# Preparing the first rows and the first chunk of W of the feed-forward part inside the last two attention groups, with the adapter block loaded first

### Which function is being tuned?

```python
x = x + autocorrelation(layernorm(x), ctx, ctx)      # FFT correlation per channel, top 12 lags, softmax,
                                                      # shifted sums of ctx, the shift held at the last row
x = x + ffn(layernorm(x))
# ffn(h) = h @ kernel + bias + (h @ A^T) @ B^T + (h @ A_shared^T) @ B_shared^T
#   A = sum_n gate[b, n] * lora_A[n],  B = sum_n gate[b, n] * lora_B[n]   (16 adapters of rank 32)
```

### Which lines change?

1. The tiles that the early work writes (`w_hi0`, `w_lo0`, `xt`, `h`, `h16`, `b_lo`, `vl`, `h_hi0`, `h_lo0`) are placed at fixed addresses over attention tiles that are free by then; `nyq`, `xrow` and `cp` change places for that. W in SBUF is held as four tiles of 512 columns.
2. W is split in another order, first the left half of the columns for all k, then the right half.
3. In the last but one step of attention (b = 7, g = 2) SP also issues `xt` of tiles 0 and 1 and `vl`, and behind the next `wc` load the four loads of chunk 0 of W.
4. In the last step (g = 3) POOL adds `vl` to tile 0, DVE takes its statistics, ACT normalises, rounds and transposes it, and DVE forms the rest, ahead of `add_output`.
5. The waits for the last stores at the end of the block are gone; they stand on SP and ACT further on in the next block.
6. The feed-forward block begins with the adapter block; W of chunk 1 follows, then chunk 2, `brow` and chunk 3. PE's order is as before: `bounds`, `adapter_in`, chunk 0. POOL runs tile 1's first add ahead of tile 0's bias.

```diff
+                    def first_rows_of_x2():
+                        sp.wait_ge(q_spec, 4 * NG)
+                        sp.wait_ge(a_spec, 4 * NG)
+                        sp.wait_ge(row_used, NG - 2 * GPB)
+                        sp.dma_start(xt[:, 0, :], x2_g[0, :, 0, :]).then_inc(s_xt[0], 16)
+                        sp.dma_start(vl[:, :], ctx[0, L - 1, :].partition_broadcast(P)).then_inc(s_vl, 16)
+                        sp.dma_start(xt[:, 1, :], x2_g[0, :, 1, :]).then_inc(s_xt[1], 16)
+
+                    def first_chunk_of_w():
+                        for part in range(2):
+                            ks = slice(part * KT // 2, (part + 1) * KT // 2)
+                            for a, dst in enumerate(("w_hi0", "w_lo0")):
+                                sp.dma_start(early[dst][:, ks, :], w_pair[a, ks, :, 0:512].rearrange("k p o -> p k o")).then_inc(s_w[part], 16)
...
                             load_weights(b, g, 1)
+                            if last and g == GPB - 2:
+                                first_rows_of_x2()
...
                                 load_weights(*ahead(b, g, 1), 0)
+                                if last and g == GPB - 2:
+                                    first_chunk_of_w()
                         sp.wait_ge(out_add, 4 * n + 4)
...
-                    sp.wait_ge(s_st, 16 * NG)
-                    sp.wait_ge(s_wst, 32 * 2 * KT)
-                    sp.wait_ge(s_ab0, 16)
...
+                        if g == GPB - 1:
+                            first_of_x2()
                         step(B - 1, g, g + 2 < GPB, g + 1 < GPB, g + 3 < GPB, False)
...
+                    act.wait_ge(vl_ok, 1)
+                    act.wait_ge(nb_ok, 1)
+                    nc.scalar.activation(h[:, :], xt[:, 0, :], ACT.Identity, bias=nb2[:, 0:1], scale=rs2[:, 0:1]).then_inc(h_ok, 1)
+                    act.wait_ge(h_ok, 1)
+                    act.wait_ge(corr_spec, 4 * NG)
+                    for q in range(2):
+                        if q:
+                            act.wait_ge(s_hh, 16)
+                        nc.scalar.activation(h16[:, :], h[:, q * D // 2:(q + 1) * D // 2], ACT.Copy).then_inc(hi_ok, 1)
+                        act.wait_ge(hi_ok, q + 1)
+                        act.dma_start_transpose(early["h_hi0"][:, q * KT // 2:(q + 1) * KT // 2, :], h16[:, :]).then_inc(s_hh, 16)
+                        act.wait_ge(lo_ok, q + 1)
+                        act.dma_start_transpose(early["h_lo0"][:, q * KT // 2:(q + 1) * KT // 2, :], h_rest[q]).then_inc(s_hl[q], 16)
...
                             weights_rest(b, g, 1)
+                            scale_of_x2()
+                            rest_of_x2()
                         add_output(b, g)
...
-                    load(0, 0)
-                    load_last(0)
+                    sp.wait_ge(s_ab0, 16)
                     sp.dma_start(ab[:, 0::2, :], ab_first).then_inc(s_first, 16)
...
+                    load_w(1, 0)
+                    load_w(1, 1)
+                    sp.wait_ge(s_wst, 32 * 2 * KT)
+                    load_w(2, 0)
+                    load_w(2, 1)
+                    sp.dma_start(brow[:, :], bias.partition_broadcast(P)).then_inc(s_brow, 16)
+                    load_w(3, 0)
+                    load_w(3, 1)
+                    sp.wait_ge(s_st, 16 * NG)
...
-                    for t in range(TT):
-                        prepare(0, t)
+                    add_last(0, 1)
+                    add_bias(0, 0)
+                    add_bias(0, 1)
```

More of the change, by code:

```diff
@@ L128, in build @@
         d_back = sb("d_back", [P, 1])
-        ps = outer.enter_context(nc.psum_tensor("ps", [P, 8, 512], FP32))
+        bn2 = sb("bn2", [P, 4, 6])
+        mv2 = sb("mv2", [P, 2])
+        ve2 = sb("ve2", [P, 1])
+        rp2 = sb("rp2", [P, 1])
+        rs2 = sb("rs2", [P, 1])
+        nb2 = sb("nb2", [P, 1])
+        ps = outer.enter_context(nc.psum_tensor("ps", [P, 8, 512], FP32))
+        early_at = -(-nc.sbuf_base // 32) * 32 + 12288
+        early = {}
+        for name, shape, dt, size in (("w_hi0", [P, KT, 512], FP16, 16384), ("w_lo0", [P, KT, 512], FP16, 16384),
+                                      ("xt", [P, 2, D], FP32, 16384), ("h", [P, D], FP32, 8192), ("h16", [P, D // 2], FP16, 2048),
+                                      ("b_lo", [P, D], FP16, 4096), ("vl", [P, D], FP32, 8192), ("h_hi0", [P, KT, P], FP16, 4096),
+                                      ("h_lo0", [P, KT, P], FP16, 4096)):
+            early[name] = nc.alloc_sbuf_tensor_at(name, shape, dt, offset=early_at)
+            early_at += size
+        xt, h, h16, vl = early["xt"], early["h"], early["h16"], early["vl"]
+        h_rest = [h[:, q * D // 2:(q + 1) * D // 2].bitcast(FP16)[:, 0:D // 2] for q in range(2)]
+        s_st = sem("s_st")
+        s_wst = sem("s_wst")
+        s_ab0 = sem("s_ab0")
+        s_w = [sem(f"s_w{k}") for k in range(8)]
+        s_xt = [sem(f"s_xt{k}") for k in range(2)]
+        s_vl = sem("s_vl")
+        vl_ok = sem("vl_ok")
+        own2 = sem("own2")
+        ve2_ok = sem("ve2_ok")
+        rp_ok = sem("rp_ok")
+        nb_ok = sem("nb_ok")
+        h_ok = sem("h_ok")
+        hi_ok = sem("hi_ok")
+        lo_ok = sem("lo_ok")
+        s_hh = sem("s_hh")
+        s_hl = [sem(f"s_hl{k}") for k in range(2)]
         mid = ExitStack()
@@ L1010, in step @@
                             weights_rest(b, g, 0)
+                        if not lead:
+                            statistics_of_x2()
                         products_even(b, g)
@@ L1197, in _, with add_last @@
                 def _(pool):
[L1198 removed]
+                    def add_last(b, t):
                         n, k = TT * b + t, t % 2
@@ L1294, in adapter_in @@
                             high, rest = (a[:, i, :, :].rearrange("p s r -> p (s r)") for a in (a_hi, a_lo))
-                            nc.tensor.matmul(dst, h_hi[:, k, i, :], high, start=(i == 0), stop=False)
-                            nc.tensor.matmul(dst, h_hi[:, k, i, :], rest, start=False, stop=False)
-                            last = nc.tensor.matmul(dst, h_lo[:, k, i, :], high, start=False, stop=(i == KT - 1))
+                            nc.tensor.matmul(dst, h_hi[k][:, i, :], high, start=(i == 0), stop=False)
+                            nc.tensor.matmul(dst, h_hi[k][:, i, :], rest, start=False, stop=False)
+                            last = nc.tensor.matmul(dst, h_lo[k][:, i, :], high, start=False, stop=(i == KT - 1))
                         last.then_inc(ax_spec, 1)
@@ L1344, in step @@
                         if more:
-                            adapter_in(*nxt)
-                    bounds(0, 0, 0)
+                            adapter_in(*ahead(b, t, 1))
+                    bounds(0, 5, 2 * P)
                     adapter_in(0, 0)
@@ L1446, in read_bound @@
                     def read_bound(b):
-                        col, bank = (2 * P, 5) if later(b, 0) else (0, 0)
                         dve.wait_ge(sc_spec, b + 1)
-                        nc.vector.tensor_reduce(bound[:, :], ps[:, bank, col:col + 4].rearrange("p (a s) -> p a s", s=2), AXX, ALU.add).then_inc(sc_read, 1)
+                        nc.vector.tensor_reduce(bound[:, :], ps[:, 5, 2 * P:2 * P + 4].rearrange("p (a s) -> p a s", s=2), AXX, ALU.add).then_inc(sc_read, 1)
                     def scales(b):
@@ L1493, in step @@
                             adapter(*nxt)
-                    statistics(0, 0)
                     dve.sem_clear(own3)
```

144 lines of the change are left out of this document (73 added, 71 removed).

### What does the profiler show before the change?

How to read it: one execution, slowest core, us unless ns; L and a number is a source line. 1 busy time by engine, 2 the same in 40 slices (tenths; PEclk the granted TensorE clock), 3 DMA queues, 4 the chain that set the end, 5 groups by cost and what they waited for, 6 DMA issues and landing times. The chain is left out here.

```text
span 3186.3 us, 37894 instructions
## 1 busy us (share of the span) xinstructions
PE 3045.5 (96%) x14387; PEld 1642.6 (52%) x14387; DVE 2074.9 (65%) x2735; ACT 1118.8 (35%) x1696; POOL 1688.8 (53%) x759
## 2 busy tenths in 40 slices
PE   5999999999999999999964999999999999999999
PEld 3566566565656656666531444444444444444444
DVE  5899999999979999999963444434443443344322
ACT  4666666665656666555311011011101111011100
POOL 6898898898979889889632112211221122112210
PEclk8999999999999999999986999999999999999999
DMA  6334434344353443433229434344344434434221
GB/s 229 125 107 161 145 137 165 128 147 158 115 185 126 169 165 125 150 131 117 106 81 311 152 104 139 122 132 129 107 134 126 132 109 130 152 106 132 93 77 40
DMA packets 280787, 430.26 MB, mean 135 GB/s; under 512 B 147440, under 2 KB 163952, under 8 KB 265072
## 3 DMA queue, kind: packets, MB, share of 16 engines
q1 hardware_dynamic: 145456, 394.43, 35.6%
q10 hardware_dynamic: 135168, 33.57, 5.7%
HBM read 308.15 MB, written 86.25 MB: 124 GB/s over the span
## 5 line engine op out<-in xcount | busy, mean ns | idle before, releaser
L1314 PE MATMUL ps<-w_hi,h_hi 128*128 128x512 f16 x2048 | 776.8, 379 | 0.5 <-DVE xt L1422 0.4
L1315 PE MATMUL ps<-w_lo,h_hi 128*128 128x512 f16 x2048 | 776.4, 379 | 0.0
L1316 PE MATMUL ps<-w_hi,h_lo 128*128 128x512 f16 x2048 | 776.4, 379 | 0.0
L1202 POOL TENSOR_TENSOR xt<-xt,vl 128x2048 f32<-128x2048 f32 x32 | 144.1, 4503 | 939.4 <-DMA xt<-x_scratch 685.1
L809 PE MATMUL ps<-op,it 128*128 128x512 f32 x1024 | 447.4, 595 | 12.8 <-DVE op L955 12.8
L734 PE MATMUL ps<-wt,fp 128*128 128x512 f16 x1536 | 338.4, 380 | 1.4 <-DVE wt L922 1.4
L1316 PEld LDWEIGHTS ps<-w_hi,h_lo 128*128 128x128 f16 x2048 | 200.4, 98 | 241.8 <-issue 0.3
L1314 PEld LDWEIGHTS ps<-w_hi,h_hi 128*128 128x128 f16 x2048 | 200.6, 98 | 240.4 <-issue 7.5
L809 PEld LDWEIGHTS ps<-op,it 128*128 128x128 f32 x1024 | 195.2, 191 | 247.5 <-issue 230.5
L1315 PEld LDWEIGHTS ps<-w_lo,h_hi 128*128 128x128 f16 x2048 | 200.4, 98 | 230.8 <-issue 0.3
L1246 ACT ACTIVATE axT<-ps 128x128 f16<-128x128 f32 x32 | 8.9, 278 | 682.1 <-PE ps L1321 682.1
(11 more groups left out here) (174 smaller groups left out, 5724.2 us busy)
## 6 DMA issues: line engine op xcount, KB each, us to landing
sg<-lora_ab SPq DMA_DIRECT2D x112, 512.0 KB, 4.8
cg<-ctx SPq DMA_DIRECT2D x32, 1024.0 KB, 5.2
xv<-x SPq DMA_DIRECT2D x32, 1024.0 KB, 5.2
x_scratch<-xv SPq DMA_DIRECT2D x32, 1024.0 KB, 6.3
xt<-x_scratch SPq DMA_DIRECT2D x32, 1024.0 KB, 5.0
out<-xt SPq DMA_DIRECT2D x32, 1024.0 KB, 3.9
xg<-x SPq DMA_DIRECT2D x30, 1024.0 KB, 8.5
xrow<-x SPq DMA_DIRECT2D x24, 1024.0 KB, 5.9
```

The costliest lines, as they stand in the source:

```text
L1202: nc.gpsimd.tensor_tensor(xt[:, k, :], xt[:, k, :], vl[:, :], ALU.add).then_inc(vl_ok, 1)
L1314: nc.tensor.matmul(ps[:, c, :], h_hi[:, k, i, :], w_hi[:, i, cols], start=(i == 0), stop=False)
L1315: nc.tensor.matmul(ps[:, c, :], h_hi[:, k, i, :], w_lo[:, i, cols], start=False, stop=False)
L1316: last = nc.tensor.matmul(ps[:, c, :], h_lo[:, k, i, :], w_hi[:, i, cols], start=False, stop=(i == KT - 1))
```

### What were the times without the change?

| | us |
|---|---|
| median of 3 runs (lowest, highest) | 3188.93 (3187.69, 3189.93) |
| the profiled execution | 3188.06 |
| its span, first to last instruction | 3186.3 |
| attention block, to its last store's issue | 1664.91 |
| last matmul of attention to first matmul of chunk 0 | 1664.16 to 1723.26 |

### What was predicted before the run?

PE was full except in the passage from attention to feed-forward; 34.0 us earlier (8.4 adapter block, 25.6 transposes) less 0.5 for gated sums is 33.5 off 3188.06: 3154.6, median about 3155; range 3147 to 3169.

### What happened to the run time?

New time over old: 0.9894, so faster.

| | us |
|---|---|
| before, median of 4 runs (lowest, highest) | 3189.43 (3187.69, 3189.97) |
| after, median of 4 runs (lowest, highest) | 3155.57 (3152.38, 3157.03) |
| ratio, with its 95% interval | 0.9894 (0.9878 to 0.9909) |
| profiled execution of after, and its span | 3155.11, 3153.3 |
| first W matmul of chunk 0, before and after | 1723.26, 1687.78 |

The kernel is faster by 33.9 us by the medians, and the forecast was 3155. The page of after shows where, in the row that stood in the earlier trace rows: slices 21 and 22 have 7 and 7 tenths in place of 6 and 4; the hole between the two parts is narrower, and no new one stands elsewhere.

The account below looks back on a forecast made before the run.

Parts of the forecast that it names:

- The end of attention: Last attention step: moved tile 0 work uses 2 to 3 of 3.6 us in hand, no slip; slipping had chance 0.14.
- The first leg: Attention's end to first adapter load: without SP's wait for the store's landing, that load goes out 3.8 us earlier.
- The second leg: Adapter block's loading: without `xt` and `vl` ahead, it lands at 1677.9, 8.4 us earlier than before.
- The other two bounds: Adapter block's landing: 3.3 us for a load without company gives 1672.6; 12.85 us under load gives 1682.
- The fourth leg: Tile 0's transposes ahead of the adapter passes: this wait goes if tile 0 is transposed by then, 25.6 us gained.
- W and the gated sums: After chunk 0's start: W has 11 us of cover; the first gated sum comes 1 to 2 us late.
- The stall of 0.5: Tile 1: late gated sums delay the fourth `finish` past its 1.32 us in hand, costing 0.5 us.
- The slow rate behind the upper bound: W loads at 306 GB/s, not 355: W through at 1722 to 1724 and a stall of 3.3 us.
- this rival: Gated sums or last W loads become the bound: PE waits 5 to 8 us at tile 1, 3160 to 3163; chance 0.06.
- The early loads bind attention: SP waits for each early W load's landing, 57 us for four; chunk 0 9 us later, 3197; slower had chance 0.02.

### Why was the prediction right, step by step?

| step | predicted | after |
|---|---|---|
| four early W issues on SP | 7 to 15 us | 6.7, just below |
| last `wc` load | 1645 to 1646 | 1644.73 |
| last W piece on DVE ends | 1651.5 to 1652.5 | 1651.05 |
| last attention addition ends on DVE | 1665 +- 1 | 1664.33 |
| store to first adapter load | 0.8 us | 0.79 |
| `mx` starts | 1677.9 (1672.6 to 1682) | 1676.50 |
| `mx` to the passes | 8.9 us | 8.75 |
| passes, released by | 2.5 us, `a_lo` | 2.53, `a_lo` |
| chunk 0 starts | 1689.3 | 1687.78 |
| first gated sum | 1720 to 1721, stall 0.5 | 1718.99, no stall |
| chunk 0 to the end | 1463 us | 1465.5 (1463.0 in the second profile) |
| profiled execution | 3154.6 | 3155.11 |

- **The end of attention** kept its place. The cover of the last additions was 3.6 us by my sum, of which 2 to 3 were to be used; DVE came to them at 1660.30, where 1662.3 less this execution's lead of 0.5 was still in time. So 1.5 us were left, in this execution. It is less in others: in the changed kernel's second profile, and with the wait for the store put back, all four additions run without an idle gap of their own in DVE's timeline (from 1663.46 and from 1658.13), so next to nothing was left. In all ten profiles the last addition still ends 0.7 us behind PE's last matmul of attention, so the end never slipped. The last `wc` load, 10.5 us later, cost DVE 2.74 us of waiting for ACT, out of that cover.
- **The first leg** was sized right, and the wait put back showed it in the profile (4.57 and 0.79 us), not in the time.
- **The second leg** was 1.4 us too long. The last issue ended at 1669.33, where I had 1669.3; the landing came 7.2 us behind, where I had 8.6, taken from the distance between the landings of `vl` and the block. The other two bounds, 3.3 us (alone) and 12.85 (the old load), would have missed by more. What `xt` and `vl` brought by leaving was not run alone. From the store's issue to `mx` it is 21.41 us in before, 16.56 with the wait put back and 12.14 in after, so some 4.9 us are left for them, where the sum had 4.6.
- **The fourth leg** went whole, 29.55 us of wait for `h_lo` in the earlier trace rows and none in after. The run with tile 0 prepared late shows that nothing else made it go.
- **W and the gated sums**: the first sum came 31.2 us behind chunk 0's start, for 29.6 before, so it is 1.6 us late as forecast, and the fourth `finish` has 0.29 us in hand for 1.32. The stall of 0.5 did not come, by that margin. The slow rate behind the upper bound does not come out of the trace: from 1686.3 to 1746 a window of before has 345 GB/s and not 306. At 345 the W loads come through within 1.1 us of where 355 has them, so the 3.3 us of stall in that bound had no row behind them. The run with chunk 0 of W late shows this rival with its price, 10.1 us of waits and 3.8 by the clock.
- **Two terms were missing** and small: the waits for the fourth `finish` in later tiles (2.2 us in one profile and 0.7 in the other, where before had 0.4) and the slow first matmuls, 0.4 us more than before. They offset the earlier start, so that the sum came out nearer to the time than its steps would have it: chunk 0 was 1.5 us early, and the rest of the span 2.5 long. That 3154.6 lies within 0.5 us of 3155.11 is to that extent luck.
- **The early loads bind attention** was the rival on the slower side. SP's four issues took 6.7 us and not 57: SP did not wait for a landing.

### What carries over to other kernels?

When a barrier stands between two parts, look which transfers behind it are small but come in series with bulk loads: a transpose or a load of 256 KB took two to four and a half times its time there, and moving it ahead of the bulk is worth more than moving the bulk. Moving a part of the bulk loads ahead of the barrier shows nothing at the first use and can still be worth its bytes further on: here at tile 1, some 13 to 16 us for 4 MB. And before taking a wait off the compute engine, ask when the last transfer of the passage is through: once that sets the end, as in the runs with chunk 0 first, reordering compute only moves the wait, and there a wait split in two also paid twice for the clock.

### What was not expected of the hardware?

- **Waits that leave PE slow.** After 1.85 us without work at the barrier PE went on at full speed (2.4 GHz), in both runs with chunk 0 first. After two waits of 2.0 us in the feed-forward block it did not: the granted clock was 0.85 and 0.83 in the 10 us around them. After 5.75 us twelve W matmuls started 0.43 us apart (1.2 GHz), after 6.45 us eight, and at chunk 0, behind waits of 17 and 3.9 us, three to five. The number does not follow the length of the wait: behind 21.6 and 3.9 us (the wait for the store) it was two, behind 29.9 and 3.9 (the adapter block behind chunk 1) seven. A wait of 2 to 6.5 us so cost 1.6 to 2.5 us beyond its own length. Waits of up to 1.2 us (the 2.2 us in three of after) left the clock at 1.00: so it is in every stretch of 60 us from 1740 to 3060. None of this was in my rivals' prices.
- **Transposes.** One of 256 KB took 3.4 us in the last attention step, and 9.1 and 14.6 us beside W loads at 339 GB/s.
- **The adapter loads beside a working PE.** With chunk 0 first, from the store's issue to `mx` it was 15.35 us (1667.28 to 1682.63), in the run with the sums early as well 15.13, where it is 12.06 to 12.74 in the five runs that have the same loads and no PE work beside them (12.14 and 12.74 in the changed kernel's two). The six loads are the same and stand in the same order, and the last two took SP 2.04 us to issue, not 0.96. What PE's work has to do with it was not told apart and stays open.
- **Attention's end** (the last store's issue) lies between 1660.6 and 1667.3 us in the ten profiles, and its differences begin in the first 140 us: the first store of `x_scratch` is issued between 136.8 and 140.2. It moves PE's later start by as much, so single profiles of this kernel compare only by distances from a common event.
